# A gate by ScalarE's silu function in place of a tanh and a VectorE product, in an adaLN block with linear attention

## The chip, the cores and the metric

One Trainium2 chip; the kernel runs on one of its cores. The metric is the device time of one execution in microseconds. "Before" is the median of three runs; the profile is of a fourth execution of the same program.

## The reference, cut to what matters

The block takes 8 sequences (batches) of 1024 tokens of width 256. Attention with 16 heads of 32 comes first, a feed-forward part on a selected eighth of the tokens second. The change lies in the attention's gate:

```python
vp = _ln(x, in_ln_w, in_ln_b) @ W_in
v, p = jnp.split(vp, 2, axis=-1)
...
o = jnp.einsum('bhij,bhjd->bhid', attn * norm[..., None], v)
o = o.transpose(0, 2, 1, 3).reshape(b, l, d_exp)
out = _ln(jax.nn.silu(p) * o @ W_out, out_ln_w, out_ln_b)
```

The attention is linear: q and k are softmaxed per head over their 32 elements, the first 8 heads decay with distance, and there is no softmax over keys. The feed-forward part (FFN) picks the 127 tokens of a batch with the largest router weight, and runs a small attention and a GELU layer on them.

## The kernel before, in words

The work goes in slots: one slot is one tile of 128 tokens of one batch, 8 slots a batch, 64 in all. Each engine has its own program, written out by hand, in which `slot_work` is called for slot i = 0..7 of batch b, and each engine waits on semaphores for the others. Batches 1 to 6 are a hardware loop; 0 and 7 are written out.

In a slot t of `slot_work`, TensorE transposes q (L831), forms the smeared keys (L810, L817), projects the keys of tile t+1 (L739 to L742), puts the biases of v and p into banks 4 and 5 of PSUM (L749), which waits for `o_n_ready` of the slot before, and projects v and p of tile t. Then come the scores of the first heads (`scores(0)`, L797), the transposes of the gated output `og` of slot t-1 (`tail_1`, L782), the transposes of the keys (L853), the q projection of t+1, the transposes of z (L732), `scores(2)` behind `probs_a`, the product of ogT with `Wo_s` (`tail_2`, L789), the key-value sums (L878, which read `v_dec` of GpSimd), the state product (L887, behind `gate_ready`, as it writes over banks 4 and 5) and the sums over keys (L895).

ScalarE, in its order: the copy of qT (L1174), the exp of k of t+1 (`exps`, L1153), then `vp_out`: the copy of v (`v_aug`, L1157) and tanh of half of p (`tanh_p`, L1160); then the copies ogT (`tail`, L1164) and k_nat (L1184), zT (`z_copy`, L1141), the exp of q of t+1 (L1153 again), Uc (L1194) and z's high half (`z_high`, L1147). VectorE copies ksT (L1530), shifts k, makes the gate in `gating` (L1466: `(tanh_p + 1) * p`, twice silu; the half is in `Wo_s`, which `scale_out` scales), multiplies the scores by the masks (`stage`, L1550 and L1565), shifts q, and in the late part of the slot runs the layernorms and `o_n` (L1608). GpSimd makes `qTd` (L571), `v_dec` (L575), several powers (L551) and `og = o_n * gate` (L621).

The projections are in units of a weight's largest magnitude: p in PSUM times `w_max[:, 3:4]` is the reference's p, and `p_half` is half of that column.

The FFN of batch b-1 is interleaved into the slots of batch b, in parts at numbered places: place 4i stands behind `vp_out` on ScalarE and ahead of `gating` on VectorE, 4i+1 ahead of the exp of q, 4i+2 and 4i+3 late in the slot:

```python
PART_AT = {3: ["wf"], 4: ["wbc"], 5: ["rank0"], 6: ["rank1"], 7: ["least"], 8: ["thr"], 9: ["place"], 10: ["index"],
           13: ["gathered"], 14: ["norm"], 15: ["hn"], 16: ["hnT"], 17: ["qkv"], 18: ["rope"], 19: ["mask"],
           20: ["mask_sel", "scores0"], 21: ["scores1"], 22: ["probs0"], 23: ["probs1"], 24: ["values"],
           25: ["foT", "plain", "wo", "hn2"], 26: ["hn2T"], 27: ["w1"], 28: ["inner", "with_y1"], 29: ["gelu"],
           30: ["gT", "w2"]}
```

So ScalarE copies mrowT (`wbc`) directly behind tanh in slot 1, hnT in slot 4 and msel (`mask_sel`) in slot 5, and TensorE waits for what read its banks (`settle`) ahead of `tail_1`. The sine is in slot 4 (`qkv`), the FFN's exps in slot 5, its tanh in slot 7. The FFN of the last batch runs alone at the end. Table loads of ScalarE are put in by the compiler.

Of the kernel before, what the change touches and what calls it, by code (L numbers as in the profile page):

```python
# [7 lines left out]
ALU = mybir.AluOpType  # L8
ACT = mybir.ActivationFunctionType
# [6 lines left out]
P = 128  # L16
# [10 lines left out]
def counted(eng, sem):  # L27

    at = {"n": 0, "batch": None, "first": 0, "per": 0, "start": 0}

    def value():
        if at["batch"] is None:
            return at["n"]
        return (at["batch"] - at["first"]) * at["per"] + at["n"]

    def step(ins):
        ins.then_inc(sem, 1)
        at["n"] += 1  # L40

    def sync():
        eng.wait_ge(sem, value())

    def link(ins):
        step(ins)
        sync()

    return link, step, sync, at
# [18 lines left out]
def after(eng, sem, count):  # L68

    if isinstance(count, int) and count <= 0:  # L70
        return
    eng.wait_ge(sem, count)


def adaln_kernel(nc, x, in_ln_w, in_ln_b, q_ln_w, q_ln_b, k_ln_w, k_ln_b, out_ln_w, out_ln_b,
# [5 lines left out]
    E = W_in.shape[1] // 2  # L81
# [23 lines left out]
    with ctx:  # L105
        def sb(name, shape, dt=F32):
            return ctx.enter_context(nc.sbuf_tensor(name, shape, dt))

        def sem(name):
            return ctx.enter_context(nc.semaphore(name))  # L110
# [5 lines left out]
        ps = ctx.enter_context(nc.psum_tensor("ps", [P, 8, 512], F32))  # L116
# [15 lines left out]
        w_max = sb("w_max", [P, 4])  # L132
        w_inv = sb("w_inv", [P, 4])
        w_ext = sb("w_ext", [P, 2, DC, 4])
        w_scale = sb("w_scale", [P, 4, DC])
        p_half = sb("p_half", [P, 1])
        ident16 = sb("ident16", [P, P], F16)
        bias3 = sb("bias3", [P, 4 * E], BF16)
        ones_bf = sb("ones_bf", [P, P], BF16)
        Wo_s = sb("Wo_s", [P, EC, D])  # L140
# [66 lines left out]
        k_nat = sb("k_nat", [P, G, P])  # L207
        v_aug = sb("v_aug", [P, H, HV])
        v_dec = sb("v_dec", [P, HD_DECAY, HV])
        tanh_p = sb("tanh_p", [P, E])  # L210
        gate = sb("gate", [P, E])
        Uc = sb("Uc", [P, G, HV])
        Sc = sb("Sc", [P, G, HV])
# [106 lines left out]
        zT_psum, zT_ready = sem("zT_psum"), sem("zT_ready")  # L320
        q_proj, q_shifted, q_exp, q_summed = sem("q_proj"), sem("q_shifted"), sem("q_exp"), sem("q_summed")
        k_proj, k_shifted, k_exp, k_scaled = sem("k_proj"), sem("k_shifted"), sem("k_exp"), sem("k_scaled")
        vp_proj, v_ready, tanh_ready, gate_ready = sem("vp_proj"), sem("v_ready"), sem("tanh_ready"), sem("gate_ready")
        qT_psum, kT_psum, qT_ready = sem("qT_psum"), sem("kT_psum"), sem("qT_ready")
        zh_ready, zl_ready, o_n_ready = sem("zh_ready"), sem("zl_ready"), sem("o_n_ready")
        ks_ready, vd_ready, qd_ready = sem("ks_ready"), sem("vd_ready"), sem("qd_ready")
# [4 lines left out]
        sums_ready, og_ready = sem("sums_ready"), sem("og_ready")  # L331
# [758 lines left out]
        def _(act):  # L1090
            link, step, sync, at = counted(act, act_links)
# [63 lines left out]
            def vp_out(t):  # L1155
                act.wait_ge(vp_proj, t + 1)
                act.activation(v_aug[:, :, 0:HD], ps[:, 4, :].rearrange("p (h e) -> p h e", e=HD), ACT.Copy  # L1157
                               ).then_inc(v_ready, 1)
                after(act, gate_ready, t)
                act.activation(tanh_p[:], ps[:, 5, :], ACT.Tanh, scale=p_half[:, 0:1]).then_inc(tanh_ready, 1)  # L1160

            def tail(t):
                act.wait_ge(ogT_psum, t + 1)
# [3 lines left out]
            def slot_work(b, i, first, last, hook):  # L1167
# [9 lines left out]
                if more:  # L1177
                    exps(t + 1, 1, (i + 1) % 2)
                vp_out(t)
                hook(4 * i)  # L1180
                if not (first and i == 0):
# [112 lines left out]
        def _(dve):  # L1294
            link, step, sync, at = counted(dve, dve_links)
# [65 lines left out]
            slink(dve.tensor_tensor(modr[r8, 2, :], m[2], outln[r8, 0, :], ALU.mult))  # L1361
            slink(dve.tensor_tensor(modr[r8, 3, :], m[2], outln[r8, 1, :], ALU.mult))
            dve.tensor_copy(mod_t[r8, 0, 0:1], mod_s[0][r8, 0:1]).then_inc(modr_ready, 1)
            step(dve.tensor_scalar(p_half[:], w_max[:, 3:4], 0.5, None, ALU.mult))
            dve.wait_ge(act_const, 1)
            slink(dve.tensor_scalar(smear[:], smear[:], 1.0, None, ALU.add))
            slink(dve.reciprocal(smear[:], smear[:]))
# [4 lines left out]
            def scale_out():  # L1372

                dve.wait_ge(ffn_loaded, FFN_LOADS)
                link(dve.tensor_scalar(Wo_s[:], Wo_s[:], p_half[:, 0:1], w_max[:, 2:3], ALU.mult, ALU.mult))

            def scale_rest(n):

# [80 lines left out]
                dve.tensor_reduce(q_sum[:, par, :], q_e.rearrange("p (h d) -> p h d", d=HD), AX, ALU.add  # L1459
                                  ).then_inc(q_summed, 1)  # L1460

            def gating(t):

                dve.wait_ge(tanh_ready, t + 1)
                after(dve, og_ready, t)
                dve.scalar_tensor_tensor(gate[:], tanh_p[:], 1.0, ps[:, 5, :], ALU.add, ALU.mult  # L1466
                                         ).then_inc(gate_ready, 1)


            def tail_a(b, i):  # L1470
                dve.wait_ge(y_psum, b * NT + i + 1)
                step(dve.bn_stats(bn1[:, 1, :], ps[:, 1, 0:D]))
# [46 lines left out]
            def slot_work(b, i, first, last, hook):  # L1519
                t = b * NT + i  # L1520
# [22 lines left out]
                if first and 3 <= i <= 3 + DC:  # L1543
                    scale_rest(i - 3)
                hook(4 * i)
                gating(t)

                dve.wait_ge(scores_a, t + 1)
                after(dve, sums_ready, t)
# [238 lines left out]
            def batch(b, first, last):  # L1788
                def hook(h):
                    if not first:  # L1790
                        for part in hook_parts(h):
                            ffn(b - 1, part)
                for i in range(NT):
                    slot_work(b, i, first, last, hook)
# [19 lines left out]
            for n in (1, 0):  # L1814
# [3 lines left out]
                if n == 1:  # L1818
# [4 lines left out]
                    softmax_kc(0)  # L1823
            softmax_q(0, 0)
            scale_out()
            batch(0, True, False)
            with dve.Fori(1, B - 1) as b:
# [66 lines left out]
```

## Time and profile before

| | |
|---|---|
| median of 3 runs | 1890.68 us (1885.41, 1907.33, 1890.68) |
| the profiled execution's own time | 1897.12 us |
| its span, first to last instruction | 1895.4 us |
| mean granted clock of TensorE | 0.857 of full |
| TensorE busy | 1613.3 us |
| VectorE busy | 1336.2 us |
| ScalarE busy | 574.2 us |
| GpSimd busy | 779.0 us |

The times come from the slowest core, of which there is one here. Busy time is the sum of an engine's instructions; matmuls are pipelined, so a busy TensorE is not one at its peak. "Idle before" an instruction is put down to the instruction that released it. DVE is VectorE, ACT is ScalarE, POOL is GpSimd, PE is TensorE's matmuls and PEld its weight loads. Start times are from the start of the span.

### The profile page before, as it was taken

To read this page: it belongs to the slowest core of one execution; us is meant where nothing else is said; L and a number is where in the kernel's file an instruction comes from. 1 tells how busy PE (TensorE), PEld (TensorE's weight loads), DVE (VectorE), ACT (ScalarE), POOL (GpSimd) and SP (SyncE) were. 2 spreads that over 40 slices of the span, in tenths; PEclk is the share of its full clock that TensorE was granted. 3 is DMA by queue.
4 is the path that set the end of the run, shared out by engine and by line. 5 is a ranking of instruction groups with operands and counts; after the bars stand their busy time and mean duration, and the time that the engine had idled before them with its cause. 6 is when DMAs were issued, how large, how long until landed. Compare 5 with 4: busy or idle time off the path is not lost. (4 is left out here: it accounts for less than half of the span.)

```text
span 1895.4 us, 40743 instructions
## 1 busy us (share of the span) xinstructions
PE 1613.3 (85%) x15384; PEld 1172.5 (62%) x15384; DVE 1336.2 (70%) x3476; ACT 574.2 (30%) x1060; POOL 779.0 (41%) x991
## 2 busy tenths in 40 slices
PE   3499999998889999998989988899899989898254
PEld 1267766666657666676667666676666766676143
DVE  6578787876886767867787768867787668865321
ACT  3323242431333232332324223232323323232121
POOL 3445545344353435434363344434453442633200
PEclk8699988998898988989789888889898888898555
DMA  6000011101010011100110010100101010100100
GB/s 188 20 13 29 23 41 20 30 18 44 10 35 21 19 35 18 38 18 16 35 35 24 12 41 13 34 19 20 39 16 34 18 34 17 32 13 12 20 11 3
DMA packets 66014, 52.89 MB, mean 28 GB/s; under 512 B 32400, under 2 KB 59680, under 8 KB 65824
## 3 DMA queue, kind: packets, MB, share of 16 engines
q1 hardware_dynamic: 40608, 43.77, 7.5%
q0 software_dynamic: 25216, 6.49, 2.1%
q8 instruction: 131, 2.15, 0.5%
q14 instruction: 59, 0.48, 0.1%
HBM read 32.13 MB, written 17.87 MB: 26 GB/s over the span
## 5 line engine op out<-in xcount | busy, mean ns | idle before, releaser
L551 POOL TENSOR_TENSOR rs<-ve,nhalf 128x1 f32<-128x1 f32 x256 | 155.9, 615 | 758.0 <-DVE ve L1390 707.0
L895 PEld LDWEIGHTS ps<-v_aug,stage 128*128 128x128 f32 x2048 | 271.8, 215 | 0.4
L895 PE MATMUL ps<-v_aug,stage 128*128 128x33 f32 x2048 | 271.7, 294 | 0.0
L739 PE MATMUL ps<-Whl,zT 128*128 128x512 f16 x512 | 210.3, 411 | 10.0 <-ACT zT L1141 10.0
L741 PE MATMUL ps<-Whl,zT 128*128 128x512 f16 x512 | 207.4, 405 | 0.0
L742 PE MATMUL ps<-Whl,zT 128*128 128x512 f16 x512 | 205.0, 400 | 0.0
L1153 ACT ACTIVATE qk_e<-qk_e,w_max 128x512 f32<-128x512 f32 x128 | 92.2, 720 | 352.0 <-DVE qk_e L1436 316.5
L797 PE MATMUL ps<-qkt 32*128 32x128 f32 x2048 | 157.5, 291 | 10.8 <-DVE stage L1550 10.5
L797 PEld LDWEIGHTS ps<-qkt 32*128 32x128 f32 x2048 | 132.2, 193 | 34.9 <-issue 16.5
L789 PE MATMUL ps<-Wo_s,ogT 128*128 128x256 f32 x512 | 142.9, 428 | 0.7 <-ACT ogT L1164 0.7
L1428 DVE TENSOR_REDUCE qk_max<-ps 128x16 f32<-128x512 f32 x128 | 88.0, 688 | 71.7 <-PE ps L749 69.9
L789 PEld LDWEIGHTS ps<-Wo_s,ogT 128*128 128x128 f32 x512 | 104.0, 211 | 20.7 <-ACT ogT L1164 0.9
L1147 ACT ACTIVATE zhl<-z 128x256 f16<-128x256 f32 x64 | 26.7, 417 | 233.4 <-DVE z L1422 233.4
L739 PEld LDWEIGHTS ps<-Whl,zT 128*128 128x128 f16 x512 | 52.6, 103 | 71.4 <-issue 36.6
L742 PEld LDWEIGHTS ps<-Whl,zT 128*128 128x128 f16 x512 | 53.1, 104 | 70.2 <-issue 17.1
L810 PE MATMUL ps<-stage,qk_e 128*32 128x128 f32 x2048 | 94.3, 343 | 0.0
L571 POOL TENSOR_TENSOR qkt<-qkt,dec_q 128x512 f32<-128x512 f32 x64 | 86.3, 1348 | 0.0
L621 POOL TENSOR_TENSOR og<-o_n,gate 128x512 f32<-128x512 f32 x64 | 82.4, 1287 | 5.1 <-DVE o_n L1608 5.1
L1530 DVE COPY qkt<-ps 128x512 f32<-128x512 f32 x64 | 44.2, 690 | 56.8 <-PE ps L817 45.1
L1466 DVE SCALAR_TENSOR_TENSOR gate<-tanh_p,ps 128x512 f32<-128x512 f32 x64 | 43.9, 686 | 54.6 <-ACT tanh_p L1160 53.5
L887 PE MATMUL ps<-Sbd,qkt 128*128 128x132 f32 x512 | 81.6, 306 | 0.0
L810 PEld LDWEIGHTS ps<-stage,qk_e 128*32 128x32 f32 x2048 | 69.8, 137 | 17.8 <-issue 15.2
(317 smaller groups left out, 3430.8 us busy)
## 6 DMA issues: line engine op xcount, KB each, us to landing
xt<-in_L_attn_x_dram SPq DMA_DIRECT2D x64, 128.0 KB, 2.2
out_dram<-ob SPq DMA_DIRECT2D x64, 128.0 KB, 1.7
x_rows<-x SPq DMA_DIRECT2D x64, 128.0 KB, 3.1
mod_b<-mod_rows SPq DMA_DIRECT2D x8, 640.0 KB, 4.7
mod_f<-mod_rows SPq DMA_DIRECT2D x8, 384.0 KB, 5.2
Wf<-in_L_ffn_w_dram SPq DMA_DIRECT2D x2, 1024.0 KB, 10.8
mod_a<-mod_rows SPq DMA_DIRECT2D x8, 256.0 KB, 3.6
big<-in_L_wmod_dram SPq DMA_DIRECT2D x1, 1536.0 KB
```

The costliest lines, as they stand in the source:

```text
L551: pool.tensor_tensor(dst, src, nhalf[0:dst.shape[0], :], ALU.pow).then_inc(done, 1)
L571: pool.tensor_tensor(qTd, qT, dec_q[:], ALU.mult).then_inc(qd_ready, 1)
L621: pool.tensor_tensor(og[:].rearrange("p (g r e) -> p g r e", g=G, r=4), o_n[:].rearrange("p (g r e) -> p g r e", g=G, r=4), gate[:].rearra ...
L739: pe.matmul(ps[:, bank, :], zT[:, i % 2, 0, c, :], Whl[:, 0, c, nn], start=(first and c == 0), stop=False)
L741: pe.matmul(ps[:, bank, :], zT[:, i % 2, 0, c, :], Whl[:, 1, c, nn], start=False, stop=False)
L742: mm = pe.matmul(ps[:, bank, :], zT[:, i % 2, 1, c, :], Whl[:, 0, c, nn], start=False, stop=(not first and c == DC - 1))
L789: mm = pe.matmul(ps[:, 1, 0:D], ogT[:, c, :], Wo_s[:, c, :], start=(c == 0), stop=(c == EC - 1))
L797: mm = pe.matmul(ps[:, 2 + r % 2, g * P:(g + 1) * P], ksT[q, g, :], qT[q, g, :], start=True, stop=True)
L810: mm = pe.matmul(ps[q, 3, g * P:(g + 1) * P], key_columns(i % 2, slice(0, P), r, g), smear_mix[:, 4 * r + g, :], start=(g == 0), stop=True ...
L895: mm = pe.matmul(ps_sums[:, g // 2, 4 * (g % 2) + r, :], probs[:, r, g, :], v_aug[:, 4 * r + g, :], start=False, stop=True, skip_group_che ...
L1153: act.activation(rows, rows, ACT.Exp, scale=w_max[:, n:n + 1]).then_inc((q_exp, k_exp)[n], 1)
L1428: step(dve.tensor_reduce(qk_max[:, n, :], ps[:, n, :].rearrange("p (h d) -> p h d", d=HD), AX, ALU.max))
```

## The change

ScalarE computes the gate with one instruction, silu of p straight out of PSUM, with the scale `w_max[:, 3:4]`. VectorE's `gating` goes, and so do `tanh_p`, `p_half` and one semaphore. ScalarE's gate now waits for `og_ready` of the slot before, as the product did. `Wo_s` is no longer halved. silu's table is another than that of exp.

```diff
--- before.py
+++ after.py
@@ -133,7 +133,6 @@
         w_inv = sb("w_inv", [P, 4])
         w_ext = sb("w_ext", [P, 2, DC, 4])
         w_scale = sb("w_scale", [P, 4, DC])
-        p_half = sb("p_half", [P, 1])
         ident16 = sb("ident16", [P, P], F16)
         bias3 = sb("bias3", [P, 4 * E], BF16)
         ones_bf = sb("ones_bf", [P, P], BF16)
@@ -207,7 +206,6 @@
         k_nat = sb("k_nat", [P, G, P])
         v_aug = sb("v_aug", [P, H, HV])
         v_dec = sb("v_dec", [P, HD_DECAY, HV])
-        tanh_p = sb("tanh_p", [P, E])
         gate = sb("gate", [P, E])
         Uc = sb("Uc", [P, G, HV])
         Sc = sb("Sc", [P, G, HV])
@@ -320,7 +318,7 @@
         zT_psum, zT_ready = sem("zT_psum"), sem("zT_ready")
         q_proj, q_shifted, q_exp, q_summed = sem("q_proj"), sem("q_shifted"), sem("q_exp"), sem("q_summed")
         k_proj, k_shifted, k_exp, k_scaled = sem("k_proj"), sem("k_shifted"), sem("k_exp"), sem("k_scaled")
-        vp_proj, v_ready, tanh_ready, gate_ready = sem("vp_proj"), sem("v_ready"), sem("tanh_ready"), sem("gate_ready")
+        vp_proj, v_ready, gate_ready = sem("vp_proj"), sem("v_ready"), sem("gate_ready")
         qT_psum, kT_psum, qT_ready = sem("qT_psum"), sem("kT_psum"), sem("qT_ready")
         zh_ready, zl_ready, o_n_ready = sem("zh_ready"), sem("zl_ready"), sem("o_n_ready")
         ks_ready, vd_ready, qd_ready = sem("ks_ready"), sem("vd_ready"), sem("qd_ready")
@@ -1156,8 +1154,8 @@
                 act.wait_ge(vp_proj, t + 1)
                 act.activation(v_aug[:, :, 0:HD], ps[:, 4, :].rearrange("p (h e) -> p h e", e=HD), ACT.Copy
                                ).then_inc(v_ready, 1)
-                after(act, gate_ready, t)
-                act.activation(tanh_p[:], ps[:, 5, :], ACT.Tanh, scale=p_half[:, 0:1]).then_inc(tanh_ready, 1)
+                after(act, og_ready, t)
+                act.activation(gate[:], ps[:, 5, :], ACT.Silu, scale=w_max[:, 3:4]).then_inc(gate_ready, 1)
 
             def tail(t):
                 act.wait_ge(ogT_psum, t + 1)
@@ -1361,7 +1359,6 @@
             slink(dve.tensor_tensor(modr[r8, 2, :], m[2], outln[r8, 0, :], ALU.mult))
             slink(dve.tensor_tensor(modr[r8, 3, :], m[2], outln[r8, 1, :], ALU.mult))
             dve.tensor_copy(mod_t[r8, 0, 0:1], mod_s[0][r8, 0:1]).then_inc(modr_ready, 1)
-            step(dve.tensor_scalar(p_half[:], w_max[:, 3:4], 0.5, None, ALU.mult))
             dve.wait_ge(act_const, 1)
             slink(dve.tensor_scalar(smear[:], smear[:], 1.0, None, ALU.add))
             slink(dve.reciprocal(smear[:], smear[:]))
@@ -1372,7 +1369,7 @@
             def scale_out():
 
                 dve.wait_ge(ffn_loaded, FFN_LOADS)
-                link(dve.tensor_scalar(Wo_s[:], Wo_s[:], p_half[:, 0:1], w_max[:, 2:3], ALU.mult, ALU.mult))
+                link(dve.tensor_scalar(Wo_s[:], Wo_s[:], w_max[:, 2:3], None, ALU.mult))
 
             def scale_rest(n):
 
@@ -1458,14 +1455,6 @@
                 dve.wait_ge(q_exp, t + 1)
                 dve.tensor_reduce(q_sum[:, par, :], q_e.rearrange("p (h d) -> p h d", d=HD), AX, ALU.add
                                   ).then_inc(q_summed, 1)
-
-            def gating(t):
-
-                dve.wait_ge(tanh_ready, t + 1)
-                after(dve, og_ready, t)
-                dve.scalar_tensor_tensor(gate[:], tanh_p[:], 1.0, ps[:, 5, :], ALU.add, ALU.mult
-                                         ).then_inc(gate_ready, 1)
-
 
             def tail_a(b, i):
                 dve.wait_ge(y_psum, b * NT + i + 1)
@@ -1543,7 +1532,6 @@
                 if first and 3 <= i <= 3 + DC:
                     scale_rest(i - 3)
                 hook(4 * i)
-                gating(t)
 
                 dve.wait_ge(scores_a, t + 1)
                 after(dve, sums_ready, t)
```

## Rows read from the trace of the kernel before

**Rows 1.** The profile page, part 1 (busy us, share of the span, instructions).

```profile
PE 1613.3 (85%) x15384; PEld 1172.5 (62%) x15384; DVE 1336.2 (70%) x3476; ACT 574.2 (30%) x1060; POOL 779.0 (41%) x991
```

**Rows 2.** Busy by stretch: PE, PEld, DVE, ACT, POOL; granted clock, DMA share, GB/s.

```profile
500.75:525.25 24.50, 23.34 (x234) 17.88 (x235) 19.37 (x65) 5.49 (x11) 11.54 (x14) 0.86 0.04 12
718.55:745.92 27.37, 27.37 (x234) 19.50 (x235) 19.56 (x65) 5.69 (x11) 12.11 (x15) 0.70 0.04 11
911.00:1117.00 206.00, 186.93 (x1801) 136.72 (x1799) 156.40 (x410) 65.90 (x121) 87.21 (x108) 0.88 0.08 21
```

**Rows 3.** TensorE's waits, 300 to 1740 us: us in total, times, longest.

```profile
PE ps L878 <- POOL v_dec L575: 35.4, 13, 4.6
PE ps L749 <- DVE o_n L1608: 17.8, 8, 3.8
PE ps L782 <- ACT hnT L1205: 15.1, 7, 2.2
PE ps L797 <- DVE stage L1550: 10.5, 10, 1.4
...
PE ps L782 <- ACT mrowT L1205: 1.3, 6, 0.2
```

**Rows 4.** Groups by line: busy us, mean ns, idle before and its releaser.

```profile
L1466 DVE SCALAR_TENSOR_TENSOR gate<-tanh_p,ps 128x512 f32<-128x512 f32 x64 | 43.9, 686 | 54.6 <-ACT tanh_p L1160 53.5 <-DVE Wf L1381 0.7
...
L1230 ACT ACT_TABLE_LOAD x8 | 10.3, 1283 | 0.1
...
L1153 ACT ACT_TABLE_LOAD x7 | 9.0, 1283 | 0.1
```

**Rows 5.** ScalarE in order of time: start us, us, instruction, [idle before <- releaser].

```profile
747.60 0.59 ACT L1184 ACTIVATE k_nat<-ps 128x512 f32<-128x512 f32 x1
...
749.49 0.60 ACT L1141 ACTIVATE zT<-ps 128x512 f16<-128x512 f16 x1 [1.29 <-PE ps L732]
...
750.72 0.72 ACT L1153 ACTIVATE qk_e<-qk_e,w_max 128x512 f32<-128x512 f32 x1 [0.63 <-DVE qk_e L1441]
...
989.08 0.58 ACT L1157 ACTIVATE v_aug<-ps 128x512 f32<-128x512 f32 x1
989.55 0.68 ACT L1160 ACTIVATE tanh_p<-ps,p_half 128x512 f32<-128x512 f32 x1
...
995.30 0.60 ACT L1141 ACTIVATE zT<-ps 128x512 f16<-128x512 f16 x1 [2.25 <-PE ps L732]
995.92 1.28 ACT L1230 ACT_TABLE_LOAD   x1
...
1015.60 0.28 ACT L1205 ACTIVATE msel<-ps 127x127 f32<-127x127 f32 x1 [0.60 <-PE ps L934]
...
1829.06 1.28 ACT L1241 ACT_TABLE_LOAD   x1
...
1834.48 2.44 ACT L1241 ACTIVATE big<-big,smx 127x127 f32<-127x127 f32 x8 [4.14 <-DVE smx L1745]
```

**Rows 6.** TensorE in order of time, of five slots.

```profile
750.47 1.99 PE L789 MATMUL ps<-Wo_s,ogT 128*128 128x256 f32 x8
...
911.77 0.66 PE L782 MATMUL ps<-ident,og 128*128 128x128 f32 x4 [0.21 <-ACT mrowT L1205]
...
990.56 1.01 PE L782 MATMUL ps<-ident,og 128*128 128x128 f32 x4 [2.22 <-ACT hnT L1205]
...
1015.49 1.36 PE L964 MATMUL ps<-qkfT 32*127 32x127 f32 x13
...
1079.45 1.16 PE L797 MATMUL ps<-qkt 32*128 32x128 f32 x16 [1.27 <-DVE stage L1550]
```

**Rows 7.** VectorE in order of time, of slots 1 and 7.

```profile
914.51 0.69 DVE L1428 TENSOR_REDUCE qk_max<-ps 128x16 f32<-128x512 f32 x1 [1.09 <-PE ps L749]
...
1077.58 0.69 DVE L1466 SCALAR_TENSOR_TENSOR gate<-tanh_p,ps 128x512 f32<-128x512 f32 x1
1078.18 1.22 DVE L1550 TENSOR_TENSOR stage<-ps,decay_mask 128x1024 f32<-128x1024 f32 x1
```

## The prediction, made before the changed kernel was run

> **What bounds the kernel now.** The first view to read is the busy time of the engines: TensorE is busy for 85% of the span [rows 1], and inside the steady loop, where batch b's attention is interleaved with the feed-forward part (FFN) of batch b-1, it is busy for 186.93 of 206 us [rows 2]. VectorE has 156.40 of the same 206 us and ScalarE only 65.90. So TensorE sets the pace, VectorE is close behind and ScalarE is two thirds empty. The share alone does not price a longer ScalarE. What does is the list of waits of TensorE from 300 to 1740 us [rows 3]: which engine is it that TensorE waits for? GpSimd's v_dec 35.4 us, VectorE's o_n 17.8 and stage (the masked scores) 10.5, and ScalarE's copies hnT 15.1 and mrowT 1.3. Each of these sits at a fixed slot of the eight of a batch, so the change can be worked out slot by slot. I call the slots 0 to 7.
>
> **What is removed, added, moved.** Removed: 64 VectorE products of 686 ns, 43.9 us, and with them VectorE's 54.6 us of idle time before them [rows 4]. Tanh and silu have the same shape and the same kind of scale, so I take silu at the 0.68 us of the tanh [rows 5]; that term is nothing. Added: a table load ahead of each silu (64), and one back to exp's table before the q-exp, except in the last slot and in the seven slots 4 where the sine has one already, as the 7 loads of L1153 show [rows 4]: 64 + 56 = 120 loads, and 120 x 1.283 = 154 us more ScalarE busy time. The row of a load gives 1,283 ns (10.3 us for 8) [rows 4].
>
> What a load does to what follows: in slot 4 zT ends at 995.30 + 0.60 = 995.90 and the load starts at 995.92, so it runs as soon as the engine is free. In the last FFN a load starts at 1829.06 while its exp waits 4.14 us for VectorE and starts at 1834.48 [rows 5]. A load therefore runs ahead of the semaphore wait of its function and is free wherever that wait is longer than 1.3 us. Where there is no wait it costs more than its length: tanh starts 0.11 us before v_aug's end (989.08 + 0.58 = 989.66 against 989.55), and this overlap is lost. The delay of silu is 989.66 + 0.02 + 1.283 + 0.02 - 989.55 = 1.43 us. Bounds of this price: 0 (all in idle time) and 1.43.
>
> The Trainium skill ("ScalarE: Activation LUTs", section "What ACT_TABLE_LOAD costs") puts a switch at about 1.28 us for the load plus about 1.38 us for a drain, 2.66 in all. The trace agrees with the first figure and not with the second for this kernel: between zT and the load, and the load and the next activation, there are only 0.02 us. By the page's figure every 1.43 below would be about 2.8; that is the third rival.
>
> **The load before the q-exp** is nearly free. In a common slot zT ends at 750.09 and the q-exp starts at 750.72, after 0.63 us of wait for VectorE [rows 5]; it would start at 751.4. Its readers are the transposes of the next slot and VectorE's sum of q at the end of this one, both far behind. ScalarE's next instruction, Uc, has its own wait for TensorE. Queued behind are Uc and z's high half; if the cover were gone the price would be 0.7 us a slot. I take 0. In slot 5 the load moves to the FFN's exps, which wait for VectorE as they do in the last FFN.
>
> **The load before silu**, by slot (the rows are one batch's; the others repeat them):
> - Common slots (2, 6, all of batch 0; the rows are of a slot 3, where the order is the same): behind silu come ogT and k_nat. k_nat ended at 747.60 + 0.59 = 748.19 [rows 5] and TensorE needs both only ahead of the product with Wo_s at 750.47 [rows 6]: 2.28 us of cover for at most 1.43. If it were gone, TensorE would wait for the difference, and I cost that at nothing. VectorE sat idle 54.6 us before its 64 products, 0.85 us each [rows 4]; it goes into stage 0.7 to 1.5 us earlier and then waits for the q projection instead. 0.
> - Slots 0 and 3: TensorE waits for GpSimd's v_dec, 35.4 us in 13 waits [rows 3], mean 2.7. The chain behind it (indirect DMA, then rs, qTd, v_dec) starts in the slot before, and ScalarE's delay lies within it. 0.
> - Slot 1: mrowT stands directly behind tanh, and TensorE's transposes of og wait for it 0.21 us before 911.77 [rows 6]. With the load mrowT ends 1.43 us later: +1.43. Is it given back? VectorE's long rank work ends in the o_n for which TensorE then waits 2.2 us [rows 3]. But that chain starts with the q maximum at 914.51, which waited 1.09 us for TensorE's q projection [rows 7], itself behind the og transposes. The chain moves along, and what VectorE saves ahead of 914.51 only lengthens its wait. +1.43 stays.
> - Slot 4: hnT stands behind tanh, and TensorE already waits 2.22 us at 990.56 for it [rows 6], 15.1 us over 7 batches [rows 3]. +1.43; no later wait of TensorE in this slot takes it back.
> - Slot 5: msel stands behind tanh. It had waited 0.60 us for TensorE; it ended at 1015.60 + 0.28 = 1015.88 [rows 5]. With silu from 1015.75 to 1016.43 it ends near 1016.65, 0.75 later. TensorE's first four score products start at 1015.49 and last to about 1016.1 [rows 6], so they cover some 0.2: +0.55. It goes on through VectorE's softmax to k_nat.
> - Slot 7: here VectorE is late. It runs without a pause through the FFN's inner terms, the product at 1077.58 and stage, and TensorE waits 1.27 us at 1079.45 for stage [rows 6, 7]. The product gone: between -0.60, its pitch to the next instruction (1078.18 - 1077.58), and -0.69, its length: -0.65.
>
> Sum of a batch: 1.43 + 1.43 + 0.55 - 0.65 = 2.76 us; over the 7 batches into which an FFN is interleaved, +19.3 us. The one change at setup, a small VectorE operation less, is lost in the loads of the start. The end of the kernel, where FFN 7 stands alone, has its sine and exp loads already: 0.
>
> **The clock.** TensorE's granted clock takes its two levels in every batch: the same slot 2 took 24.50 us at a mean of 0.86 and 27.37 us at 0.70 [rows 2]. A stretch at 1.2 GHz costs up to 27.37 - 24.50 = 2.87 us there. The waits in slots 1 and 4 grow to 1.64 and 3.65 us. In slot 4 the clock is already low at that place: the four transposes of og take 1.01 us there and 0.66 in slot 1 [rows 6]. Bounds: 0 and 2.87 us for each, 0 to 40 us in all. I take 0.4 us a batch, +3: near the low end, since in slot 1 wide matmuls stand on both sides of the wait, and in slot 4 the clock has fallen anyway.
>
> Sum: 19.3 + 3 = +22 us, 1.2%. The profiled execution took 1897.12 us, which gives 1919; the median of the three runs is 1890.68, 0.3% under it, and the prediction stands on the median: 1913 us.
>
> **The rivals.**
> 1. Slower by the clock. The mechanism is the same, and the longer waits in slots 1 and 4 each leave TensorE at 1.2 GHz for one stretch more: +19 + 40 = +59, 1950. For it: the two levels made 2.87 us of difference in one slot [rows 2]. Against: slot 1 has wide matmuls on both sides of the wait. Chance 0.12.
> 2. Faster. VectorE's relief decides: o_n, stage and the thresholds are late in the loop, and 0.69 us taken out of each slot, with 0.85 us of wait on average, pulls TensorE forward. Place: the o_n wait of slot 2 (17.8 us), slot 7's stage (10.5) [rows 3]. Price: 17.8 + 10.5 = 28 at most, if all loads are covered: 1863. It decides if TensorE's wait for mrowT in slot 1 disappears, so that the q maximum starts earlier. Against it: exactly this start waits for TensorE [rows 7]. Chance 0.10.
> 3. The load is dearer than its row, with the engine emptied around it: 2.8 where I have 1.43, about 1.9 in slot 5: (2.8 + 2.8 + 1.9 - 0.65) x 7 = +48, 1939. This is the time by the skill's figure above. Chance 0.06.
> 4. The change does not do what it says: silu's table also holds exp, or the load is placed where ScalarE idles ahead of v_aug, so nothing is delayed. Only slot 7 gains: 7 x -0.65 = -5, 1886. Against: sine loads are placed directly before the sine although the copy before it would have worked with either table [rows 5]. Chance 0.12.
>
> The forecast itself has 0.60. Its own spread, 1.0 to 1.6%, straddles 1%, which is about what a measurement of this kernel can tell from no change. I put 0.38 of its 0.60 above 1% and 0.22 below. Slower: 0.38 + 0.12 + 0.06 = 0.56. Within 1%: 0.22 + 0.12 = 0.34. Faster: 0.10. The range leaves out the faster rival and the upper half of the first: 1880 to 1945.
>
> **What would show it.** In the profile after: some 137 table loads of 1.28 us (before: 15 in [rows 4], one at the start, one in the last FFN) and ScalarE near 728 us busy; VectorE near 1292. TensorE's wait for mrowT about 1.6 us instead of 0.21 and for hnT about 3.6 instead of 2.2, in each of 7 batches; its wait for stage in slot 7 about 0.6. The wait for o_n stays near 2.2. It is wrong if o_n's wait shrinks (rival 2), if gaps appear around the loads (rival 3), if the granted clock of a batch falls well under 0.88 (rival 1), or if TensorE begins to wait for ogT, k_nat or Uc in common slots, which I cost at nothing.

## The result and the profile after

The changed kernel took 1916.09 us, the kernel before 1898.06, medians of 20 runs each; the ratio is 1.0102, 95% interval 1.0075 to 1.0129. The ratio is worked out from the single runs, without those over 1.5% above the fastest of their kernel, and is not the ratio of the two medians; the same holds for the ratios below. The forecast was +22 us on 1890.68 (1913), or 1.2%; the kernel is slower by 1.0%. The experiments below show that two of the terms under that sum were too small, with opposite signs, and in part cancelled.

Part 1 of the page of the changed kernel, busy time by engine, to be set against [rows 1]:

```profile
PE 1609.5 (84%) x15384; PEld 1167.7 (61%) x15384; DVE 1297.3 (68%) x3411; ACT 718.7 (38%) x1172; POOL 781.6 (41%) x991
```

ScalarE has 144.5 us more (574.2 to 718.7), VectorE 38.9 us less, TensorE the same within 4 us. In a span of 1911.3 us instead of 1895.4 TensorE is therefore busy for no longer; it waits more. The groups of ScalarE that the change made, in the view by line (busy us, mean ns, idle before):

```profile
L1158 ACT ACT_TABLE_LOAD x64 | 82.1, 1283 | 1.1
L1151 ACT ACT_TABLE_LOAD x56 | 71.8, 1283 | 1.0
L1158 ACT ACTIVATE gate<-ps,w_max 128x512 f32<-128x512 f32 x64 | 44.0, 687 | 0.8
...
L1239 ACT ACT_TABLE_LOAD x8 | 10.3, 1283 | 0.1
...
L1228 ACT ACTIVATE trig<-ang 127x16 f32<-127x16 f32 x8 | 1.7, 209 | 1.3 <-DVE ang L1701 1.3
```

There are 64 loads ahead of silu, 56 ahead of the q-exp and 8 ahead of the FFN's exps, of 1,283 ns each as before [rows 4], and silu takes 687 ns, as the tanh did. The eight loads of L1230 ahead of the sine are gone: with silu's table in place the sine (now L1228) needs none. With the one at the start that makes 129 loads, where I had 137.

TensorE's waits from 300 to 1755 us (total, times, longest), to be set against [rows 3]:

```profile
PE ps L876 <- POOL v_dec L573: 29.9, 13, 4.2
PE ps L780 <- ACT hnT L1203: 25.2, 7, 3.6
PE ps L747 <- DVE o_n L1596: 24.6, 9, 3.8
...
PE ps L780 <- ACT mrowT L1203: 10.8, 6, 2.6
...
PE ps L978 <- ACT Uc L1192: 5.7, 4, 1.4
...
PE ps L795 <- DVE stage L1538: 4.4, 7, 0.7
```

hnT went from 15.1 to 25.2 us, on average 1.44 more in each of 7 batches; mrowT from 1.3 to 10.8 in six, 1.6 more each. stage lost 6.1 us. The wait for o_n, which I had left as it was, grew from 17.8 to 24.6 us: in slot 1 it is 3.7 or 3.8 us in all seven batches, where the kernel before had 3.8 in three and 2.2 in four. In those four a wait of 1.1 us for VectorE's `thr` has gone instead. v_dec lost 5.5 us, and Uc, ScalarE's copy behind the q-exp, grew from 2.9 us to 5.7. ScalarE in slot 4, in order of time, against [rows 5]:

```profile
1002.93 0.58 ACT L1155 ACTIVATE v_aug<-ps 128x512 f32<-128x512 f32 x1
1003.53 1.28 ACT L1158 ACT_TABLE_LOAD   x1
1004.82 0.69 ACT L1158 ACTIVATE gate<-ps,w_max 128x512 f32<-128x512 f32 x1
1005.41 0.37 ACT L1203 ACTIVATE hnT<-ps 128x254 f32<-128x254 f32 x1
...
1010.24 0.60 ACT L1139 ACTIVATE zT<-ps 128x512 f16<-128x512 f16 x1 [1.80 <-PE ps L730]
1010.73 0.21 ACT L1228 ACTIVATE trig<-ang 127x16 f32<-127x16 f32 x1
```

v_aug ends at 1003.51, the load starts 0.02 us later, silu starts 0.01 us behind the load, hnT 0.10 us before silu's end. Silu starts 1.89 us behind v_aug's start, tanh did so after 0.47: +1.42, where I had worked out 1.43. The sine follows zT with no load. What this does to TensorE's transposes of og, in slot 1 of batches 1 and 4 and in slot 4 of batch 4:

```profile
263.91 0.66 PE L780 MATMUL ps<-ident,og 128*128 128x128 f32 x4 [2.62 <-ACT mrowT L1203]
...
927.52 0.66 PE L780 MATMUL ps<-ident,og 128*128 128x128 f32 x4 [1.64 <-ACT mrowT L1203]
...
1005.83 1.12 PE L780 MATMUL ps<-ident,og 128*128 128x128 f32 x4 [3.37 <-ACT hnT L1203]
```

The middle row is the forecast for slot 1 (0.21 us before, 1.64 now). The first is the same place with 2.62 us, which happened in two of the seven batches (1 and 5).

To see where the 16 us of span went I cut both executions at the start of v_aug in slot 0 of batch 1 and in the last slot. That window of the kernel before, and behind it that of the changed kernel (length, TensorE's busy time first, the granted clock third from the end):

```profile
238.66:1727.75 1489.09, 1354.80 (x13212) 992.98 (x13212) 1110.62 (x2915) 472.20 (x866) 643.08 (x793) 0.88 0.09 25
```

```profile
240.74:1749.52 1508.78, 1353.67 (x13212) 990.70 (x13212) 1078.61 (x2860) 596.13 (x962) 645.71 (x793) 0.89 0.09 25
```

The loop took 1508.78 us instead of 1489.09, +19.7. TensorE's idle time in it (length less busy time) went from 134.3 to 155.1 us, +20.8, and its busy time changed by -1.1. The start and batch 0 added 2.1 us, the end took 5.9 us off, with TensorE at a clock of 0.62 instead of 0.59; the forecast had nothing for either.

Below, the length of a slot is the time from the start of its v_aug to the next one's. From the kernel before to the changed one, in the mean of batches 1 to 6, TensorE's idle time grew by 1.97 us in slot 1, 1.25 in slot 4 and 0.43 in slot 5, and fell by 0.48 in slot 7 (forecast: 1.43, 1.43, 0.55 and -0.65).

### The profile page after: what moved, and what is told of

It is laid out like the page before. It is cut to its first block and busy times, and to the rows that moved or that the text cites. A ratio compares the mean times of both kernels' runs of the same rounds, so it can differ in the third digit from the quotient of the medians.

```text
span 1911.3 us, 40727 instructions
## 1 busy us (share of the span) xinstructions
PE 1609.5 (84%) x15384; PEld 1167.7 (61%) x15384; DVE 1297.3 (68%) x3411; ACT 718.7 (38%) x1172; POOL 781.6 (41%) x991
## 5 line engine op out<-in xcount | busy, mean ns | idle before, releaser
L737 PE MATMUL ps<-Whl,zT 128*128 128x512 f16 x512 | 213.6, 417 | 10.0 <-ACT zT L1139 10.0
L739 PE MATMUL ps<-Whl,zT 128*128 128x512 f16 x512 | 210.1, 410 | 0.0
L740 PE MATMUL ps<-Whl,zT 128*128 128x512 f16 x512 | 207.3, 405 | 0.0
L795 PE MATMUL ps<-qkt 32*128 32x128 f32 x2048 | 153.0, 285 | 4.4 <-DVE stage L1538 4.4
L795 PEld LDWEIGHTS ps<-qkt 32*128 32x128 f32 x2048 | 128.3, 188 | 28.7 <-issue 17.3
L787 PE MATMUL ps<-Wo_s,ogT 128*128 128x256 f32 x512 | 133.0, 405 | 0.7 <-ACT ogT L1162 0.7
L1538 DVE TENSOR_TENSOR stage<-ps,decay_mask 128x1024 f32<-128x1024 f32 x64 | 78.3, 1224 | 52.0 <-PE ps L795 50.3
L787 PEld LDWEIGHTS ps<-Wo_s,ogT 128*128 128x128 f32 x512 | 97.8, 199 | 18.7 <-ACT ogT L1162 0.9
L780 PE MATMUL ps<-ident,og 128*128 128x128 f32 x256 | 47.6, 315 | 48.5 <-ACT hnT L1203 25.2
L1158 ACT ACT_TABLE_LOAD x64 | 82.1, 1283 | 1.1
```

Source lines behind the costliest of these rows:

```text
L737: pe.matmul(ps[:, bank, :], zT[:, i % 2, 0, c, :], Whl[:, 0, c, nn], start=(first and c == 0), stop=False)
L739: pe.matmul(ps[:, bank, :], zT[:, i % 2, 0, c, :], Whl[:, 1, c, nn], start=False, stop=False)
L740: mm = pe.matmul(ps[:, bank, :], zT[:, i % 2, 1, c, :], Whl[:, 0, c, nn], start=False, stop=(not first and c == DC - 1))
L787: mm = pe.matmul(ps[:, 1, 0:D], ogT[:, c, :], Wo_s[:, c, :], start=(c == 0), stop=(c == EC - 1))
L795: mm = pe.matmul(ps[:, 2 + r % 2, g * P:(g + 1) * P], ksT[q, g, :], qT[q, g, :], start=True, stop=True)
```

## The experiments

The ratios below are to the kernel before, run on the same chip in the same rounds, with 95% intervals. There were three sets of rounds, in which the kernel before had medians of 1898.41 us (the first four experiments), 1894.01 (the next four) and 1892.02 (the last four, with the moved wait); across sets, compare ratios and not times. The expectations call the runs loads_only, relief_only, copies_first, silu_late, loads_at_q, product_later, tanh_late and silu_later, in this order; before_sc, relief_sc, after_sc and silu_late_sc are those with the moved wait.

**The loads alone.** The tanh of the kernel before becomes silu; the product stays. The gate is then (silu(p/2)+1)*p.

```diff
-  act.activation(tanh_p[:], ps[:, 5, :], ACT.Tanh, scale=p_half[:, 0:1])
+  act.activation(tanh_p[:], ps[:, 5, :], ACT.Silu, scale=p_half[:, 0:1])
```

> The kernel before, with silu in place of tanh and nothing else: the loads come, VectorE's product stays (the gate becomes (silu(p/2)+1)*p, which is not the reference's). Theory A (loads cost in slots 1, 4 and 5 by the copies behind silu, and besides the product, standing ahead of the masked scores on VectorE, now waits for a silu that is 1.43 us later): dearer than the change itself. Slots 1, 4, 5 as predicted, 3.4 x 7 = +24 us, and in common slots stage ends about 0.5 us after TensorE wants it, some 40 slots x 0.5 = +20: ratio to before 1.02 to 1.025, and TensorE's wait for stage well over 10.5 us. Rival B (the parts simply add: loads +24, relief -5): 1.013, and the wait for stage stays near 10 us.

Measured 1.0160 (1.0111 to 1.0209), 1926.66 us. A wait of a common slot of batch 0, and the totals from 87 to 1755 us:

```profile
153.71 1.16 PE L797 MATMUL ps<-qkt 32*128 32x128 f32 x16 [0.55 <-DVE stage L1550]
```

```profile
PE ps L797 <- DVE stage L1550: 28.1, 41, 1.3
PE ps L782 <- ACT hnT L1205: 21.8, 7, 3.6
...
PE ps L782 <- ACT mrowT L1205: 14.5, 7, 2.3
```

In the kernel before TensorE was idle for only 0.1 us in batch 0. Now batch 0 took 164.4 us instead of 151.9. The wait for stage is 28.1 us in 41 waits against [rows 3]'s 10.5 in 10: the product stands ahead of the masked scores and waits for the late silu. The mechanism of theory A is there, with a price below its range; the ratio lies between both theories' numbers and does not tell them apart, the list of waits does. One reason for the low price is in slot 0, which no term here covers: it took 22.5 us in the mean of batches 1 to 6 against 26.1 in the kernel before, with shorter waits for v_dec (0.7 to 2.1 us in batches 2 to 6, where it was 2.7 to 3.5).

**The relief alone.** The changed kernel with tanh in silu's place, so that nothing is loaded; the gate is tanh(p).

```diff
-  act.activation(gate[:], ps[:, 5, :], ACT.Silu, scale=w_max[:, 3:4])
+  act.activation(gate[:], ps[:, 5, :], ACT.Tanh, scale=w_max[:, 3:4])
```

> The changed kernel with tanh in place of silu: no loads beyond those of before, VectorE's product is gone (the gate becomes tanh(p), which is not the reference's). Theory A: only slot 7 gains, 7 x 0.65 = 5 us; ratio 0.997 (0.993 to 1.000); wait for stage falls from 10.5 to about 5 us; the wait for o_n stays near 20 us. Rival B (VectorE decides the late part of slots): o_n's wait falls too, gain 15 to 28 us, ratio 0.985 to 0.992.

Measured 0.9880 (0.9841 to 0.9918), 1877.07 us: 21 us gained, where theory A had 5. Two of TensorE's waits from 300 to 1735 us, and the loop's window:

```profile
PE ps L747 <- DVE o_n L1596: 20.8, 10, 3.8
...
PE ps L795 <- DVE stage L1538: 5.4, 8, 0.8
```

```profile
238.95:1712.08 1473.13, 1345.35 (x13212) 980.75 (x13213) 1081.21 (x2860) 471.94 (x867) 644.68 (x793) 0.89 0.10 26
```

Neither theory holds whole. The waits do what A said: stage falls from 10.5 to 5.4 us, o_n does not fall (17.8 to 20.8). The loop is 16.0 us shorter, though, and its idle time fell only from 134.3 to 127.8, by 6.5 us. The other 9.5 us are TensorE's busy time, from 1354.8 to 1345.4 for the same instructions, at a granted clock of 0.89 in place of 0.88. So the gain is real, and in this pair of profiles it comes more through the clock than through the waits. The clock of the whole runs shows this only faintly: 0.857 to 0.864 in six runs, 0.850 to 0.863 in the kernel before.

From here the loads' price follows: the changed kernel is 1916.09 - 1877.07 = 39 us over this one. By profile the loop went from 1473.13 to 1508.78, 35.7 us, of which idle 27.3 and busy 8.3.

These sizes belong to one order of the two steps. In the other order, loads first, the loads cost 1926.66 - 1898.41 = 28 us and the relief gives 1926.66 - 1916.09 = 11. Measured each alone, +28 and -21 add up to +7, and together they gave +18. The gap of 11 us is about as wide as the intervals of the three ratios leave it uncertain, so whether the parts add is not settled.

**The copies ahead of silu.** The FFN's copies of slots 1, 4 and 5 go ahead of silu. `gate_out` is the gate's instruction, taken out of `vp_out`.

```diff
   vp_out(t)
-  hook(4 * i)
+  early = [part for part in hook_parts(4 * i) if part in ("wbc", "hnT", "mask_sel")]
+  if not first:
+      for part in early:
+          ffn(b - 1, part)
+  gate_out(t)
+  if not first:
+      for part in hook_parts(4 * i):
+          if part not in early:
+              ffn(b - 1, part)
```

> The changed kernel with the FFN's copies of slots 1, 4 and 5 (mrowT, hnT, msel) moved ahead of silu on ScalarE; as many loads as in the changed kernel. Theory A: the waits for mrowT and hnT fall to 0.2 us or less and to about 1.5 us or less (tanh's 0.57 us goes too), and the changed kernel's +18 us is gone with 0.6 x 3 more per batch: ratio to before 0.985 to 0.995. Rival B (the loads cost through the clock or through the engine being emptied, spread over all slots): the waits fall but the time stays above before, ratio 1.003 or more.

Measured 0.9908 (0.9873 to 0.9943), 1883.23 us, with the same 129 loads. Theory A holds. mrowT has left the list of waits, and hnT is 6.7 us in 6 waits, 1.1 each:

```profile
PE ps L780 <- ACT hnT L1213: 6.7, 6, 1.6
PE ps L978 <- ACT Uc L1202: 6.4, 5, 1.4
```

Moving three short copies past silu undoes the loss and 15 us more: 1916.09 - 1883.23 = 33 us of the changed kernel's time hung on them. Not all of that is the loads. The copies no longer wait for the gate's own 0.57 us either, an estimated 0.57 x 3 x 7 = 12 us, which leaves some 21 of the loads' 39 us that this run places in the copies.

**silu behind k_nat**, so that the load falls into ScalarE's wait for TensorE's transposes of z.

```diff
                               ).then_inc(k_nat_ready, 1)
+  gate_out(t)
   if not (last and i >= NT - 2):
       z_copy(t + 2, i)
```

> The changed kernel with silu behind the copy of k_nat, so that the load falls into ScalarE's wait for TensorE's transposes of z; as many loads or a few more (the scores1 exps need one of their own). Theory A: as copies_first, ratio 0.985 to 0.995, with ogT and k_nat on time in every slot; the FFN's slot 5 may lose 1 us because zT, load and exps stand behind silu there. Rival B: silu is now so late that TensorE waits for gate_ready, or Uc comes late and holds probs0 and hook places 4i+2; then a new wait of TensorE on gate or on Uc of 0.5 us or more per slot, ratio above 1.005.

Measured 0.9877 (0.9824 to 0.9929), 1871.54 us. A common slot of ScalarE:

```profile
746.33 0.59 ACT L1184 ACTIVATE k_nat<-ps 128x512 f32<-128x512 f32 x1
746.94 1.28 ACT L1160 ACT_TABLE_LOAD   x1
748.24 0.69 ACT L1160 ACTIVATE gate<-ps,w_max 128x512 f32<-128x512 f32 x1
748.82 0.59 ACT L1139 ACTIVATE zT<-ps 128x512 f16<-128x512 f16 x1
749.43 1.28 ACT L1151 ACT_TABLE_LOAD   x1
750.73 0.72 ACT L1151 ACTIVATE qk_e<-qk_e,w_max 128x512 f32<-128x512 f32 x1
```

The load runs from 746.94 to 748.22, where the kernel before idled 1.29 us ahead of zT [rows 5], and zT follows silu without a gap. No wait on the gate is in TensorE's list. This version computes the reference's gate with silu and is 1.2% faster than the kernel before, 27 us by the medians.

**Both loads at the q-exp.** relief_only, with a silu of one column directly ahead of the q-exp: two loads there, none ahead of the gate.

```diff
   if more:
+      act.activation(junk[:], w_max[:, 3:4], ACT.Silu)
       exps(t + 1, 0, 0)
```

> relief_only (tanh as the gate) with a one-column silu directly ahead of the q-exp, so that both table loads, 2.57 us, stand there and none stands ahead of the gate. Theory A (a load between zT and the q-exp is covered): the time of relief_only, ratio to before 0.986 to 0.994; the wait of TensorE for Uc may rise by a few us. Rival C (the q-exp load carries a good part of the 39 us between relief_only and the change): 5 us or more for each of the two loads, ratio 0.995 or more, with waits of TensorE for Uc or for the transposes of q.

Measured 1.0105 (1.0059 to 1.0152), 1913.76 us: by the ratios 2.2% over relief_only, some 42 us. Theory A is refuted as a statement on all slots. By slot it holds in some: slots 1, 2 and 3 took 27.00, 25.50 and 25.68 us in the mean of batches 1 to 6, in relief_only 27.01, 25.60 and 25.70. Slot 5 took 34.69 against 28.47, with 2.1 us given back in slot 6, and slot 7 took 1.5 us more. TensorE's wait in slot 5:

```profile
PE ps L979 <- ACT Uc L1194: 19.3, 7, 4.4
```

That is 19.3 us in 7 waits (relief_only has one, of 0.9 us): behind the FFN's 8 exps ScalarE runs on without a gap, and two loads more put Uc late, which TensorE needs for the FFN's probabilities. The changed kernel has no load at this place, since its load comes ahead of the FFN's exps, into ScalarE's wait for VectorE. So the run prices a place of its own rather than the changed kernel's; but the rule "a load ahead of the q-exp costs nothing" holds only where ScalarE idles.

**The product behind stage**, in the kernel before.

```diff
-  gating(t)

   dve.wait_ge(scores_a, t + 1)
...
   decay_mask[:].rearrange("p r g i -> p r (g i)"), ALU.mult).then_inc(probs_a, 1)
+  gating(t)
```

> The kernel before with VectorE's product behind stage (the masked scores) in place of ahead of it; nothing else. Theory D (what the relief is worth is the product's place ahead of stage, not its 44 us of work): most of relief_only's gain, ratio 0.985 to 0.995, wait for stage near 5 us. Rival E (it is the work taken off VectorE): ratio 0.996 to 1.003.

Measured 0.9962 (0.9930 to 0.9994), 1886.03 us. That is the lower edge of rival E's range, and the interval reaches into theory D's: the place gives about a third of relief_only's gain (1.2%), and anything from a twentieth to more than a half fits the interval. That the rest is the work itself is the likely reading. TensorE's wait for stage fell to 6.9 us.

**tanh behind k_nat and the product behind the keys' scaling**, no loads added.

```diff
                                ).then_inc(k_nat_ready, 1)
+  gate_out(t)
...
   softmax_kc((i + 1) % 2)
+  gating(t)
```

> The kernel before with tanh behind the copy of k_nat on ScalarE and the product behind the scaling of the keys on VectorE; no loads added. Theory D (order alone decides): the copies of slots 1, 4 and 5 are 0.57 us earlier than before, and stage too, so it is as fast as silu_late or faster, ratio 0.982 to 0.990. Rival E (work on VectorE decides): 0.7 us a slot slower than silu_late, ratio 0.993 or more.

Measured 1.0001 (0.9967 to 1.0034), 1897.51 us: theory D falls as it was put. With tanh where silu_late has silu and no load added it gains nothing, and silu_late, with 129 loads, is 1.2% faster. That fits rival E, that VectorE's 0.69 us a slot are worth having, but does not prove it, as the late product has costs of its own that silu_late lacks: batch 0 took 156.3 us against 151.5 there, with a wait of 1.0 us for the gate in its first slot, and TensorE was idle 1.42 us in slot 6 (silu_late: 0.79).

**silu behind zT**, one step later.

```diff
   if not (last and i >= NT - 2):
       z_copy(t + 2, i)
+  gate_out(t)
```

> The changed kernel with silu behind zT (one step later than silu_late). zT is no longer behind the load, the q-exp stands behind two loads and silu, 3.3 us. Theory A: as silu_late within 0.3%, ratio 0.984 to 0.992, since zT has slack either way. Rival B: in the short slots of batch 0 the q-exp and Uc come late and the gate comes after TensorE wants banks 4 and 5: batch 0 grows by more than 0.5 us a slot, ratio above 0.993.

Measured 0.9955 (0.9919 to 0.9990), 1884.92 us. The ratio is rival B's, its mechanism only in part. Batch 0 took 157.7 us against 151.5 in silu_late, but all of that is in its first slot, 23.6 us against 16.0, where TensorE waits 1.2 us for the gate and the clock is 0.71 against 1.00; the other seven are no longer than there. In the loop TensorE was idle 1.50 us in slot 6 against 0.79: the wait for foT, an FFN copy of ScalarE, grew from 3.3 us in 7 waits to 9.5. The place behind k_nat came out better than its neighbour, though the intervals of the two just touch.

**Slot 0 and the clock.** In slot 0 of batches 2 to 7 the kernel before takes 27 to 29 us, in relief_only 21.4 and 20.6 in two of them (batches 2 and 6). The window of such a slot of the kernel before, and of relief_only in a short one:

```profile
882.40:909.60 27.20, 24.39 (x222) 18.84 (x223) 16.77 (x43) 5.60 (x11) 10.49 (x15) 0.75 0.19 59
```

```profile
451.10:472.40 21.30, 19.67 (x230) 14.27 (x232) 16.80 (x42) 5.31 (x10) 10.16 (x14) 1.00 0.14 46
```

The granted clock is 0.75 in one, 1.00 in the other; TensorE's wait for v_dec in it was 2.81 and 1.61 us. The wait's length alone does not decide it: in slot 0 of the changed kernel's batch 5 TensorE waits 3.0 us for v_dec, the clock is 1.00 and the slot takes 22.5 us. v_dec is late because GpSimd waits at the end of slot 7 for the scatter of the FFN's rows. In the last four runs this wait stands in slot 1 of the next batch, and batch 1 of GpSimd's program is written out ahead of its loop:

```diff
+  if i == 1:
+      after(pool, s["scattered"], (b - 1) * 16)
...
-  if i == NT - 1 and not first:
-      pool.wait_ge(pool_const, 1)
+  if i == NT - 1 and last:
       pool.wait_ge(s["scattered"], b * 16)
...
+  batch(1, False, False)
-  with pool.Fori(1, B - 1) as b:
+  with pool.Fori(2, B - 1) as b:
```

> The kernel before, with GpSimd's wait for the scatter of the FFN's rows moved from the end of slot 7 to slot 1 of the batch after (where it has long landed). Theory F (in slot 0 TensorE waits some 3 us for v_dec, and behind waits that long it runs 12 us at 1.2 GHz, which makes slot 0 27 us in place of 21): slot 0 falls to 20 to 22 us in batches 2 to 7, 6 x 6 = 36 us, and the wait for v_dec loses some 17 us of its 35; ratio 0.978 to 0.985. Rival G (the clock in slot 0 falls for what stands around it, whatever the wait): only the wait goes, 6 x 3 = 18 us, and is partly lost again, ratio 0.990 to 0.996.

> relief_only with the same moved wait. The question is why relief_only gained 21 us where its waits give 6.5. Theory F (the rest was slot 0 staying at 2.4 GHz in two of seven batches): with slot 0 fast in both, the relief is worth only its waits, 4 to 9 us against before_sc, ratio to before 0.975 to 0.981. Rival B (VectorE's relief is worth 20 us of itself): 18 us or more under before_sc, ratio 0.970 or less.

> The changed kernel with the same moved wait. Theory F: slot 0 fast in all batches, slots 1 and 4 as in the changed kernel: 22 to 35 us over relief_sc, ratio to before 0.988 to 0.998, and over before_sc by 15 to 28 us. Rival (the loads' cost in slot 4 is mostly clock, and would go with a different phase): 10 us or less over relief_sc.

> silu_late with the same moved wait: the version for use. Theory F: the gains add, 1871 - 30 = about 1840 us, ratio 0.965 to 0.975, idle time of TensorE in the loop near 90 us. Rival: silu_late's later zT and q-exp now stand in the way in slot 0, ratio above 0.980.

| with the moved wait | us | ratio to the kernel before | interval |
|---|---|---|---|
| kernel before | 1859.12 | 0.9810 | 0.9771 to 0.9850 |
| relief only | 1831.99 | 0.9666 | 0.9631 to 0.9701 |
| changed kernel | 1874.27 | 0.9907 | 0.9872 to 0.9942 |
| silu behind k_nat | 1839.16 | 0.9699 | 0.9659 to 0.9739 |

Theory F holds for slot 0, and rival G does not: in batches 2 to 7 it is 18.7 to 19.9 us long, with the wait gone and the clock at 2.4 GHz (1.00) in five of the six. The row below took 7.6 us less than the one above, for a wait of some 3. Over the loop the six slots are 49 us shorter and the loop 34 (1489.09 to 1455.07): 15 us come back in other slots. The slot of the kernel before with the moved wait:

```profile
877.86:897.48 19.62, 19.62 (x232) 14.34 (x234) 16.32 (x43) 5.39 (x10) 9.45 (x13) 1.00 0.16 53
```

But it falls as the reason why the relief was worth 21 us. With slot 0 equal in both, the relief still gives 27 us (1859.12 to 1831.99; theory F had 4 to 9), the loads cost 42 (1831.99 to 1874.27; it had 22 to 35), and their sum is +15. Of those that compute the reference's gate, silu behind k_nat with the moved wait is the fastest, 3.0% below the kernel before (TensorE's idle time in its loop is 112.8 us, where I had expected near 90). It is 7 us over the version without added loads (1831.99), the loads and the new place taken together; without the moved wait it was 6 us under it. The loops of the three, kernel before, relief only, changed, each with the moved wait:

```profile
238.40:1693.47 1455.07, 1334.79 (x13212) 978.01 (x13212) 1110.38 (x2915) 469.90 (x866) 641.59 (x793) 0.90 0.10 26
```

```profile
239.48:1668.69 1429.21, 1310.27 (x13212) 958.84 (x13212) 1073.19 (x2860) 469.90 (x866) 645.07 (x793) 0.92 0.10 26
```

```profile
238.19:1711.01 1472.82, 1336.59 (x13212) 977.80 (x13213) 1076.20 (x2860) 594.80 (x963) 643.86 (x794) 0.90 0.10 26
```

From the first to the second the idle time is 120.3 and 118.9 us; the 25.9 us by which the loop is shorter are almost wholly busy time at a higher granted clock, 0.92 against 0.90. The clock of the whole runs says the same: 0.867 to 0.873 in six runs of the first, 0.878 to 0.887 in six of the second. From the second to the third idle grows by 17.3 and busy by 26.3.

Now that slot 0 is equal, the loads' cost can be placed. From the second to the third, in the mean of batches 1 to 6:

| | slot 1 | slot 4 | slots 5 and 6 | the other four together |
|---|---|---|---|---|
| longer by, us | 2.75 | 2.51 | 1.83 | 0.0 |
| idle time of TensorE, more by | 1.12 | 1.29 | 0.65 | -0.77 |

That is 7.1 us a batch, where the forecast's terms for slots 1, 4 and 5 were 3.4. All of it is in the slots whose FFN copies stand behind silu and in the one after slot 5, and none in the other four. Slot 5 alone is 5.1 us longer and slot 6 gives 3.3 back.

## Why the prediction was right, and where not

The forecast of +22 us came out at +18, and the loop's idle time, the quantity that I had worked out slot by slot, grew by 20.8 us against 19.3. That near agreement is partly luck as well, since waits that I had left as they were moved both ways: o_n +6.8 us, v_dec -5.5, thr -4.5. Point by point:

- **The price of a load** was right: 1.42 us by the rows against 1.43, with 0.02 us around a load. Rival 3, a switch of about 2.8 us, is refuted for this kernel. The Trainium skill ("ScalarE: Activation LUTs", section "What ACT_TABLE_LOAD costs") puts a switch at 2.66 us; the 1.28 us of the load in it agree with the rows, the 1.38 us of drain do not appear in any of them.
- **Slots 1 and 4** were right in their waits (mrowT +1.43 in five batches and +2.41 in two, hnT +1.44 on average in seven), and wrong in what is at their side: the wait for o_n in slot 1 was taken as 2.2 us from a mean in [rows 3] whose longest is 3.8, and it became 3.8 everywhere. Common slots cost nothing, as batch 0 shows: 153.1 us with the loads and 153.1 without them (relief_only), 151.9 in the kernel before. copies_first takes the loss away by moving three copies, which places at least half of the loads' price behind silu; the table by slots with the moved wait places all of it in slots 1, 4, 5 and 6.
- **Slot 5** was right in size, +0.43 us of idle time against 0.55, but not in its route: the wait for k_nat through VectorE's softmax grew from 0.53 to 0.76 us in three batches, and in the other four TensorE waits 1.44 us for Uc (before: in two). That it would also be the slot that lengthens most (+2.8 us, with 2.1 given back in slot 6) was not foreseen.
- **Slot 7** was right in its wait: stage is 0.68 us there in six batches and 0.36 in the last, where I had 0.6.
- **The number of loads** was wrong: 120 more, I had said, but the eight of the sine went. That is 10 us of ScalarE's time and, by the rows, of no one else's. Rival 4, a table shared with exp or loads in idle time, did not come: 64 loads stand ahead of silu and 56 ahead of the q-exp.
- **The relief term**, 5 us, was mis-sized: measured alone it is 21 us, 27 with slot 0 made equal, and 11 with the loads in place. I had priced only TensorE's waits. Rival 2 came near that size (28 at most) with a mechanism that did not show: the wait for o_n did not fall.
- **The clock term**, +3 us, was mis-sized too. In the same order the loads cost 39 us (42 with the moved wait), where I had 24 (the 19.3, plus slot 7's relief of 4.6 that stands in it) for their waits, 27.3 by profile, and 3 for the clock. By profile the busy time at a lower clock is 8.3 us, and 26.3 with the moved wait. Slot 4 fits rival 1's mechanism: with the longer wait the clock is 0.78 to 0.89 there, 0.87 to 0.93 in the kernel before. Slot 4 of two batches of the changed kernel, then one of relief_only:

```profile
562.90:593.43 30.53, 27.63 (x230) 19.03 (x231) 20.66 (x57) 10.94 (x18) 10.47 (x16) 0.78 0.08 26
1002.93:1028.83 25.90, 22.96 (x230) 16.76 (x231) 20.57 (x57) 10.94 (x18) 10.46 (x16) 0.89 0.12 32
```

```profile
984.50:1009.26 24.76, 23.33 (x231) 16.71 (x232) 20.55 (x57) 10.95 (x19) 10.49 (x16) 0.93 0.12 34
```

The first took 30.53 us at a granted clock of 0.78, against 24.76 us at 0.93. In slot 1 the two batches with the wait of 2.62 us took 30.0 us and the others 28.4. So the two errors, about 16 us of relief too little and 39 - 27 = 12 us of loads too little, mostly cancelled (22 - 16 + 12 = 18), and the right total is partly luck. How much luck depends on the order: with the loads taken first the errors are about 6 us of relief and 1 of loads. The chances I gave to either sign were as wide as that deserves.

Open: why TensorE's clock held better when VectorE had 0.69 us less to do in each slot, with nearly the same idle time of TensorE. The runs show the size, the sign in two pairs (0.88 to 0.89, 0.90 to 0.92) and that slot 0 is not it. It is no general effect of the missing product: copies_first and silu_late lack it too, and their loops have less idle time than the kernel before (117.7 and 110.1 us against 134.3) and more busy time (1366.1 and 1363.1 against 1354.8). No run isolates it.

## What to carry to other kernels

A table load is priced by what stands behind it in the engine's order until that engine next idles, not by its 1.3 us: with the same 129 loads the new gate made this kernel 1.0% slower or 1.2% faster, by where silu stood. When an edit has a gain and a cost, measure each alone and in both orders; here +39 and -21, or +28 and -11, looked like a small +18. Where TensorE runs at two clocks, a list of waits prices only half of an edit: compare its busy time for equal instructions as well.

## What the runs showed of the hardware that was not expected

- A wait of TensorE of some 3 us in slot 0 went, in most batches but not all, with a stretch at 1.2 GHz: removing the wait took the slot from 27.2 us at a clock of 0.75 to 19.6 at 1.00.
- silu's table also serves the sine and the FFN's tanh: neither L1228 nor the tanh has a load in the changed kernel, so a function moved to another table can take loads away elsewhere.
- The same slot's length takes few values (slot 1: 28.4 or 30.0 us, slot 4: 25.9 to 27.2, or 30.5; all of the changed kernel), and in slot 4 the two long ones are those with the low clock (0.78).
